# Asking for the second half's residual tiles between the stores of the first half's FFN results

## What was changed

After `out_store(0, s)` with s of 8 or more, SP now issues `xr_load(1, s - 8)`. So 24 of the second half's 32 residual loads stand between the first half's stores, each eight stores behind the store from its buffer. The last eight, tiles 24 to 31, stay where they were, after the row S and between the f_loads of half 1. No wait inside `xr_load` changes, and no other engine's program does.

```diff
+AHEAD = 8
...
         for h in range(2):
             for s in range(NBATCH):
-                xr_load(h, s)
+                if h == 0 or s >= NBATCH - AHEAD:
+                    xr_load(h, s)
                 if s >= 24 and s % 2 == 0:
                     f_load(h, (s - 24) // 2)
...
                 out_store(h, s)
+                if h == 0 and s >= AHEAD:
+
+                    xr_load(1, s - AHEAD)
```

## The program it belongs to

```python
xn = _layernorm(x, axis=-1)
x = x + _L0_attn_ref(xn, wq, wk, wv, wo, inv_freq) + _L0_ffn_ref(xn, weight)
```

## The kernel as it stood

| what | us |
|---|---|
| median of 3 runs | 1243.97 |
| lowest and highest of them | 1217.37, 1316.13 |
| the profiled execution's own time | 1218.33 |
| its span (slowest core, first to last instruction) | 1216.8 |
| spans of the eight cores | 1212.8 to 1216.8 |
| mean granted TensorE clock of the cores | 0.996 to 0.998 |

### Profiler output for the unedited kernel

One profiled execution on the slowest core, in us unless ns is written; L12 is line 12 of the kernel. 1 busy time (PEld: TensorE's weight loads), 2 busy tenths in 40 slices (PEclk: granted clock), 3 DMA queues, 4 the chain that ended last, 5 costly groups with the idle time before them and its releaser, 6 DMA issues.

```text
span 1216.8 us, 18506 instructions; the slowest of 8 cores (1212.8 to 1216.8 us)
## 1 busy us (share of the span) xinstructions
PE 1177.2 (97%) x6208; PEld 569.6 (47%) x6300; DVE 563.7 (46%) x857; ACT 286.1 (24%) x810; POOL 348.4 (29%) x358
## 2 busy tenths in 40 slices
PE   3899999999999999999999999999999989999998
PEld 2444444444445555544444445555544434444443
DVE  4568412212436665644343316888622229873221
ACT  4655300000006666400000015555200000000000
POOL 0010012323223323101111105555433434432333
PEclk9999999999999999999999999999999999999999
DMA  9599655657987786899998864555454579543442
GB/s 246 123 220 240 114 106 119 123 120 150 189 180 180 180 181 138 180 217 202 185 201 180 161 121 104 110 135 131 105 178 159 140 181 233 84 124 121 163 149 78
DMA packets 64123, 190.15 MB, mean 156 GB/s; under 512 B 7584, under 2 KB 7712, under 8 KB 61984
## 3 DMA queue, kind: packets, MB, share of 16 engines
q0 software_dynamic: 18432, 67.12, 35.0%
q1 hardware_dynamic: 45600, 121.85, 32.6%
HBM read 230.85 MB, written 25.20 MB: 210 GB/s over the span
## 4 chain that ended last, share of the span: by engine, by line
PE 92%; DMA 5%; issue 1%; DVE 1%; SPq 1%; POOL 0%; POOLq 0%; DVEq 0%
PE mm L428 88%; DMA KV<-x 3%; PE tr L469 1%; PE av L482 1%; PE sc L453 1%; PE tr L472 1%; DMA G<-xr 1%; DMA BA<-wf 1%; DMA W<-wq 1%; SPq L268 0%; DVE G L655 0%; DVE G L672 0%; DVE BB L600 0%; DVE KV L619 0%; DVE BB L603 0%
## 5 line engine op out<-in xcount | busy, mean ns | idle before, releaser
L428 PE MATMUL mm<-R,W 128*128 128x512 bf16 x5029 | 1112.0, 380 | 11.7 <-DVE G L680 4.6
L428 PEld LDWEIGHTS mm<-R,W 128*128 128x128 bf16 x5120 | 498.2, 98 | 596.1 <-issue 11.3
L619 DVE CAST KV<-mm 128x512 bf16<-128x512 f32 x64 | 44.2, 691 | 246.6 <-PE mm L428 246.6
L792 ACT ACTIVATE KV<-mm 128x512 bf16<-128x512 f32 x64 | 38.2, 597 | 384.3 <-PE mm L428 384.3
L672 DVE SCALAR_TENSOR_TENSOR G<-mm,wsc,S 128x512 f32<-128x512 f32 x64 | 48.0, 750 | 171.1 <-PE mm L428 171.1
L812 ACT ACTIVATE G<-sc,nmax 128x128 bf16<-128x128 f32 x256 | 90.4, 365 | 110.4 <-DVE nmax L627 100.7
L884 POOL TENSOR_TENSOR G<-G,rsum 128x512 bf16<-128x512 bf16 x64 | 66.2, 1035 | 156.9 <-DVE rsum L636 156.9
L904 POOL TENSOR_TENSOR KV<-KV,G 128x512 f32<-128x512 f32 x60 | 75.9, 1266 | 119.9 <-DVE G L672 119.6
L898 POOL TENSOR_TENSOR G<-KV,BA 128x512 f32<-128x512 f32 x60 | 75.8, 1267 | 37.1 <-DVE R L660 19.1
L655 DVE TENSOR_TENSOR G<-G,BB 128x512 f32<-128x512 f32 x64 | 60.7, 948 | 28.9 <-POOL G L898 28.3
L870 POOL DMA_DIRECT2D W<-wv x32 | 24.3, 759 | 171.3 <-PE mm L428 167.5
(11 more groups left out here) (65 smaller groups left out, 564.5 us busy)
## 6 DMA issues: line engine op xcount, KB each, us to landing
G<-wf SPq DMA_DIRECT2D x37, 512.0 KB, 7.1
KV<-x SPq DMA_DIRECT2D x16, 1024.0 KB, 11.8
W<-wq POOLq DMA_DIRECT2D x32, 512.0 KB, 8.0
W<-wk POOLq DMA_DIRECT2D x32, 512.0 KB, 7.3
W<-wv POOLq DMA_DIRECT2D x32, 512.0 KB, 7.4
W<-wo POOLq DMA_DIRECT2D x32, 512.0 KB, 5.8
W<-wfq SPq DMA_DIRECT2D x32, 512.0 KB, 3.7
KV<-xr SPq DMA_DIRECT2D x60, 256.0 KB, 3.8
```

The costliest lines, as they stand in the source:

```text
L428: m = e.matmul(mm[n % 4][:], W[u % NW][:, c * 128:(c + 1) * 128], mov, start=(c == 0), stop=(c == KC - 1))
L619: e.tensor_copy(qk_out(h, stg_, ob, t), bank_view(n, stg_)).then_inc(v_ev, 1)
```

## Forecast, written ahead of the run

TensorE (PE) was taken as the bound, busy 1177.2 of 1216.8 us. 1218.33 - 4.6 (wait) - 2.7 (slow clock) = 1211.0 us; the forecast's own range was 1207 to 1215, the whole range 1204 to 1241.

## Timing with the edit

The kernel now needs 0.56% less time.

| | before | after |
|---|---|---|
| median of 6 runs, us | 1217.81 | 1210.37 |
| ratio, 95% interval | | 0.9944, 0.9932 to 0.9955 |
| the profiled execution's span, us | 1216.8 | 1209.4 |
| spans of the eight cores, us | 1212.8 to 1216.8 | 1205.8 to 1209.4 |

By the ratio the kernel is 0.56% faster (0.45 to 0.68%), which is 6.8 us (5.5 to 8.3); the medians of the six runs lie 7.4 us apart. Both kernels have executions far above these (1316.13 before, 1443.13 after), in which the cores of a die run at a lower clock: the medians hold them, as the 1243.97 shown ahead of the prediction did, and the ratio leaves them out.

The account below looks back on a forecast made before the run.

Parts of the forecast that it names:

- The wait: At the start of half 1, PE's wait for o_out on DVE goes whole: gain 4.6 us.
- Time in hand: First bank of half 1 free at 991.7 against a need at 997.55: 5.8 us in hand.
- The slow clock: Behind PE's gap, the stretch at 1.2 GHz disappears: gain 2.7 us, bounds nothing to 2.7.
- SP's queue: Between half 0's stores, added load issues and waits delay nothing that matters; f_loads have 17 to 21 us spare: cost 0.
- The DMA engines: In (0, SF), early loads add 0.26 DMA share, 1.10 at its end; landings lengthen, PE isn't slowed: cost 0.
- The rival that ends slower: SP falls behind on early loads and delays f_loads, deciding from 19.8 us landings; 1228.4 us at 24; chance 0.05.
- Nothing gained: Loads don't really go early, or the time comes back at tile 31; 1218 us; chance 0.06.
- another wait in the place: POOL's first centring of half 1 or the bank's release held otherwise; 1213.7 us or a little more; chance 0.08.
- The last tiles: Tiles 24 to 31 stay behind; tile 31 keeps 3.0 us in hand before and after: cost 0.

Follow-up runs that it names:

- Experiments 1: Kernel before with only residual tiles 0 and 1 of half 1 asked for early, behind stores 8 and 9; ratio to before 0.9965.
- experiment 2: Kernel before with residual tiles 0 to 3 of half 1 asked for early, behind stores 8 to 11; ratio to before 0.9952.
- experiment 6: Changed kernel with useless additions on POOL ahead of half 1's first centring; ratio to before 0.9936 with 3 additions, 0.9989 with 7.
- experiments 3: Kernel before with 20 useless matmuls on PE ahead of the fifth group of (1, SO), filling the gap; ratio to before 0.9987.
- experiment 8: Changed kernel with the 11 f_loads of (0, SF) asked for three blocks later; ratio to the kernel before 1.0083.
- experiments 1 and 7: The run with two early tiles, 0.9965, and the changed kernel with early loads doubled: 1.0047 with DVE waiting for all copies at once, 0.9941 with later waits.
- experiment 4: Kernel before with half 1's row S asked for behind residual tiles 0 to 3, no load early; ratio to before 0.9975.

## Looking back

### Why the prediction was right

- *The wait.* 4.6 us on core 0 went whole, and on each core its own 3.8 to 6.0. Experiments 1 and 2 narrow it: it was the head of the row of tiles, the first two for all cores and the third for half of them (the fourth, moved with it in experiment 2, was not tried alone). The other 20 of the 24 moved loads do nothing for the time.
- *Time in hand.* Worked out 5.8 us, measured 6 to 7 by experiment 6. DVE began at 987.98 (forecast: near 988), the bank was free at 991.2 (991.7).
- *The slow clock.* The term was a real one, tied to PE standing by experiments 3 and 6 from both sides. Its size, 2.7 us, was taken from one core; the eight cores have 1.6 to 2.7. The slowest core of the profiled execution had the largest. The forecast ratio was 0.9940 and the measured one is 0.9944; the sum was 7.3 us, the stage lost 6.95 in the mean, and the whole times give 6.8 (5.5 to 8.3) by the ratio and 7.4 by the medians. That one of these meets 7.3 within 0.1 is luck: the measurement is not that fine, and core 2 or 5 would have given a term of 1.6.
- *SP's queue.* Nothing lost, right, and the spare time of the f_loads is where I had it (experiment 8). One store on each core is 3 us late (on core 6 the stores at 961.89 and 968.37), less than a group; it waits for POOL, which stands 4.3 us at a W<-wo issue there, and does so in the kernel before too.
- *The DMA engines.* PE's cost of nothing was right, the landings were not. The share was forecast 1.10 and is 1.04. "Residual and W landings may grow to about 10 us": W<-wo held (10.2 at most), but the longest residual load of the changed kernel took 9.9 to 13.4 us by core, 12.6 on core 6, and experiments 1 and 7 had 15 to 24. At 13.4 only 0.4 us were left of the 13.8 that SP's wait for the load four tiles before allows. The maximum of one burst on one core was no bound.
- *The rival that ends slower* was said to decide from a landing of 19.8 us. Experiment 7 had landings of up to 24.0 us and no loss. The sum of that rival is over the 14 loads ahead of the last f_load, and there (issued from 903 to 952) no landing passed 10.0 us in either form: the long ones came later, when no f_load was left to be held. So no run reached its condition, and whether 19.8 us is where it decides stays open.
- *Nothing gained, or another wait in the place*: neither came. The last tiles are as tight as before: the wait of POOL for KV<-xr is 17.8 us in 4 in both profiles.

The predicted 1211.0 stands against 1210.37. On the clock's term, the Trainium skill (TensorE: Matmul & The Clock Gate, The HAM clock gate) says that the number of slow matmuls changes from run to run of one kernel. The trace agrees that it isn't fixed: here the loss differs between the cores of one run, 1.6 to 2.7 us (the third line of the table). It was right to go by the profiled execution and not by the median of the three runs.

### What to carry to other kernels

Look for the place where a queue with an order written by hand turns from the last stores of one stage to the first loads of the next. The engine that bounds the kernel pays for it if the work that its free buffers allow (here four banks, 13.8 us) is shorter than the way of the first load through all engines. It is enough to ask early for the few tiles at the head, and the distance made no difference here: one store behind and eight gave the same time. Price a gap on PE by its length and the slow stretch behind it together, by core; here that was 4.8 and 2.1 us in the mean of the cores.

### What the runs showed of the hardware

- A gap of 3.0 to 6.0 us on PE (the kernel before, experiments 4 and 6) was followed by a loss of 1.6 to 4.1 us, different on each core of the same run; on core 0 the windows show the clock at the 1.2 GHz level there (0.51 before, 0.50 in experiment 6). With the gap filled by matmuls of no use there was none. Shorter gaps had it only sometimes: in experiment 4, by core, 2.0 and 2.6 us were followed by a loss of 1.8 to 1.9, and 2.1, 2.3 and 2.7 us, as 2.7 in experiment 1, by 0.1 to 0.2. Longer gaps did not cost in proportion: 9.6 to 13.7 us in the first form of experiment 7 were followed by a loss of 2.2 to 4.3.
- 256 KB residual loads, one in 3.45 us, landed in 2.7 to 3.4 us (medians of the cores) when issued from 903 to 930, and in 6.6 to 8.7 when issued from 980 to 990; with two in 3.45 us (second form of experiment 7) it was 4.0 to 5.0 and 17.7 to 20.6. In between, at 953 to 956.5 on the cores with rows here, the software DMAs of W<-wo begin. That these are the cause was not tried. A wait for one chosen transfer has to be priced by the longest, and not by the median.
- At 270 GB/s and a DMA share of 0.95 for 82 us, PE kept its pace of 16 matmuls in 3.45 us.
